# Moving the causal masks of an attention from TensorE to VectorE and GpSimd

**Trace summary.** How to read it: one execution, slowest core, us unless ns; L and a number is a source line. 1 busy time by engine, 2 the same in 40 slices (tenths; PEclk the granted TensorE clock), 3 DMA queues, 4 the chain that set the end, 5 groups by cost and what they waited for, 6 DMA issues and landing times. The chain is left out here.

```text
span 2640.9 us, 51776 instructions
## 1 busy us (share of the span) xinstructions
PE 2452.5 (93%) x19976; PEld 1476.1 (56%) x19976; DVE 1905.4 (72%) x3690; ACT 1478.6 (56%) x2662; POOL 1035.5 (39%) x1004
## 2 busy tenths in 40 slices
PE   6899999999999999999977999679999997999999
PEld 4467676766767666676753444442232234566665
DVE  5778878778786788768867665547899975765544
ACT  3466666667676676666764443313567775533322
POOL 2255645556464565645754666400011003410000
PEclk8899999999999999999988999775999998999999
DMA  3000000000000000000016446220000001522121
GB/s 112 1 12 7 11 8 2 11 8 11 7 12 1 7 12 8 11 1 8 12 37 145 125 125 134 71 96 1 1 25 25 2 1 43 168 82 65 60 73 49
DMA packets 51835, 105.05 MB, mean 40 GB/s; under 512 B 9288, under 2 KB 13512, under 8 KB 51592
## 3 DMA queue, kind: packets, MB, share of 16 engines
q1 hardware_dynamic: 50376, 100.96, 13.4%
q0 software_dynamic: 1216, 0.79, 0.1%
HBM read 94.84 MB, written 6.68 MB: 38 GB/s over the span
## 5 line engine op out<-in xcount | busy, mean ns | idle before, releaser
L559 POOL TENSOR_TENSOR a_p_lo<-a_p,a_p_hi 128x512 f16<-128x512 f32 (+3 forms) x640 | 651.1, 1024 | 581.7 <-ACT a_p_hi L715 577.9
L714 ACT ACTIVATE a_p<-a_s 128x512 f32<-128x512 f32 (+3 forms) x640 | 360.1, 563 | 214.3 <-DVE a_s L792 213.2
L792 DVE TENSOR_TENSOR a_s<-a_ps_s,a_neg_rows 128x512 f32<-128x512 f32 (+3 forms) x640 | 385.7, 603 | 125.9 <-PE a_ps_s L633 79.6
L646 PE MATMUL a_ps_z<-a_v_hi,a_p_hi 128*128 128x129 f16 x2176 | 397.5, 220 | 3.4 <-DVE a_zn L802 3.4
L648 PE MATMUL a_ps_z<-a_v_hi,a_p_lo 128*128 128x129 f16 x2176 | 397.3, 220 | 0.0
L647 PE MATMUL a_ps_z<-a_v_lo,a_p_hi 128*128 128x128 f16 x2176 | 396.7, 219 | 0.0
L1871 DVE TENSOR_REDUCE a_partial<-a_ps_m 128x1 f32<-128x512 f32 (+3 forms) x640 | 346.4, 602 | 43.7 <-PE a_ps_m L1795 21.2
L1852 ACT ACTIVATE a_p<-a_ps_s 128x1024 f32<-128x1024 f32 (+3 forms) x320 | 267.9, 896 | 165.6 <-PE a_ps_s L1822 165.3
L766 DVE TENSOR_REDUCE a_partial<-a_ps_aux 128x1 f32<-128x512 f32 (+3 forms) x640 | 360.1, 598 | 0.0
L715 ACT ACTIVATE a_p_hi<-a_s 128x512 f16<-128x512 f32 (+3 forms) x640 | 354.2, 553 | 0.0
L646 PEld LDWEIGHTS a_ps_z<-a_v_hi,a_p_hi 128*128 128x128 f16 x2176 | 212.7, 98 | 38.1 <-DVE a_zn L802 11.3
(11 more groups left out here) (347 smaller groups left out, 5411.9 us busy)
## 6 DMA issues: line engine op xcount, KB each, us to landing
f_cw<-cw SPq DMA_DIRECT2D x160, 256.0 KB, 4.0
w_stage<-in_f_chunks SPq DMA_DIRECT2D x25, 384.0 KB, 3.1
wa_stage_odd<-in_w_odd SPq DMA_DIRECT2D x10, 640.0 KB, 3.9
f_experts<-in_f_experts SPq DMA_DIRECT2D x8, 512.0 KB, 9.2
f_cw<-cw SPq DMA_DIRECT2D x16, 224.0 KB, 3.1
wa_stage_even<-in_w_even SPq DMA_DIRECT2D x9, 384.0 KB, 3.0
set_wmod<-in_wmod SPq DMA_DIRECT2D x2, 1536.0 KB, 8.9
f_cw<-cw SPq DMA_DIRECT2D x16, 192.0 KB, 2.9
```

The lines of the kernel that those rows point to most:

```text
L559: nc.gpsimd.tensor_tensor(p_lo[:, u % PR, c:QB], p32[:, u % EB, c:QB], p_hi[:, u % PR, c:QB], ALU.subtract).then_inc(p_lo_ready, 1)
L646: nc.tensor.matmul(z[:, 0:P + 1], p_hi[:, u % PR, q], v_hi[v][:, kt, 0:P + 1], start=(kt == 0 and t % 2 == 0), stop=False)
L714: nc.scalar.activation(p32[:, u % EB, c:QB], s32[:, u % SR, c:QB], ACT.Exp, scale=scale)
L792: nc.vector.tensor_tensor(s32[:, u % SR, c:QB], ps_s[:, u % SB, c:QB], neg_rows[:, h % 2, qb * QB + c:(qb + 1) * QB], ALU.add).then_inc(s_ ...
```

**Timings so far.**

- median of 3 runs: 2636.79 us (2635.36 to 2638.35)
- profiled execution: 2642.68 us, span 2640.9 us
- 200 to 300 us: busy PE, DVE, ACT, POOL: 96.78, 81.89, 66.53, 56.80 us of 100, granted clock 1.00
- 600 to 700 us: 98.80, 77.84, 69.84, 55.54 us of 100, granted clock 1.00
- 1300 to 1400 us (the attention ends): 80.51, 63.93, 63.21, 51.69 us of 100, granted clock 0.88
- DVE, 512 columns: reduction (L766), addition (L792): 678 ns, 683 ns in the mean
- ACT, 512 columns: exponentials (L714, L715): 627 ns, 616 ns in the mean

**Reference program.**

```python
q = jnp.einsum('bsd,hed->bhse', x, W_Q)
k = jnp.einsum('bsd,hed->bhse', x, W_K)
v = jnp.einsum('bsd,hed->bhse', x, W_V)
scores = jnp.einsum('bhse,bhme->bhsm', q, k) * scale
causal = jnp.triu(jnp.ones((seq_len, seq_len), dtype=bool), k=1)
scores = jnp.where(causal, jnp.float32(-1000000000.0), scores)
pattern = jax.nn.softmax(scores, axis=-1)
z = jnp.einsum('bhsm,bhme->bhse', pattern, v)
out = jnp.einsum('bhse,hde->bsd', z, W_O)
```

**Change tried.** The mask matmul behind each diagonal MAX and S product goes. For the maxima, DVE's reduction over a diagonal block becomes an instruction that adds a mask tile and takes the maximum, with the sum written to a spare tile. For the scores, Pool adds the mask to a copy of the negative maxima for each diagonal unit, four pieces for each BCAST (steps ROWS), and DVE's SUB reads that copy in those units.

```diff
-    start += prep(0) + [("COMBINE", 0)] + [("BCAST", 0, b) for b in range(NB)]
+    start += prep(0) + [("COMBINE", 0)] + [(kind, 0, b) for b in range(NB) for kind in ("BCAST", "ROWS")]
...
                 if u >= len(UNITS) - NB:
-                    steps.append(("BCAST", h + 1, u - (len(UNITS) - NB)))
+                    b = u - (len(UNITS) - NB)
+                    steps += [("BCAST", h + 1, b), ("ROWS", h + 1, b)]
...
+        causal = m.sb("causal", [P, QB])
+        summed = m.sb("summed", [P, TPB, QB], BF16)
+        ahead = m.sb("ahead", [P, QB])
+        own_rows = m.sb("own_rows", [P, NB, sum(OWN_COLS)])
...
+                elif kind == "ROWS":
+                    b = s[2]
+                    pool.wait_ge(t_free, at(place["BCAST", h, b], "T") + 2)
+                    if h > 0:
+                        pool.wait_ge(s_read, at(place["S", h - 1, UNITS.index((b, TPB * (b + 1) - 1))], "S") + 1 + SB)
+                    for t in range(TPB):
+                        to = own_rows[:, b, sum(OWN_COLS[:t]):sum(OWN_COLS[:t + 1])]
+                        nc.gpsimd.tensor_tensor(to, neg_rows[:, h % 2, b * QB + t * P:(b + 1) * QB], ahead[:, 0:OWN_COLS[t]],
+                                                ALU.add).then_inc(rows_masked, 1)
...
-                    nc_last = nc.tensor.matmul(bank[:, 0:n], q_hi[:, h % 2, qt * P:(qt + 1) * P],
-                                               k_hi[:, h % 2, kb * QB:kb * QB + n], start=True, stop=not diagonal)
-                    if diagonal:
-                        nc_last = nc.tensor.matmul(bank[:, n - P:n], ident_bf[:], mask_q[:], start=False, stop=True)
-                    nc_last.then_inc(aux_filled, 1)
+                    nc.tensor.matmul(bank[:, 0:n], q_hi[:, h % 2, qt * P:(qt + 1) * P],
+                                     k_hi[:, h % 2, kb * QB:kb * QB + n], start=True, stop=True).then_inc(aux_filled, 1)
...
-                    diagonal = kt >= TPB * qb
-                    last = nc.tensor.matmul(out, k_lo[:, h % 2, keys], q_hi[:, h % 2, q], start=False, stop=not diagonal)
-                    if diagonal:
-                        last = nc.tensor.matmul(ps_s[:, u % SB, c:c + P], ident_bf[:], mask_t[:], start=False, stop=True)
-                    last.then_inc(s_filled, 1)
+                    nc.tensor.matmul(out, k_lo[:, h % 2, keys], q_hi[:, h % 2, q], start=False, stop=True).then_inc(s_filled, 1)
...
-                    nc.vector.tensor_reduce(partial[:, qt, kb:kb + 1], ps_aux[:, n % AB, 0:cols], AX_X, ALU.max).then_inc(aux_free, 1)
+                    if kb < qt // TPB:
+                        nc.vector.tensor_reduce(partial[:, qt, kb:kb + 1], ps_aux[:, n % AB, 0:cols], AX_X, ALU.max).then_inc(aux_free, 1)
+                    else:
+                        if qt >= TPB or h > 0:
+                            hb, qtb = (h, qt - TPB) if qt >= TPB else (h - 1, NT - TPB + qt)
+                            dve.wait_ge(aux_free, at(place["MAX", hb, qtb, qtb // TPB], "AUX") + 1 + AB)
+                        nc.vector.tensor_tensor_reduce(out=summed[:, qt % TPB, 0:cols], in0=ps_aux[:, n % AB, 0:cols], in1=causal[:, QB - cols:QB],
+                                                       scale=1.0, scalar=LOWEST, op0=ALU.add, op1=ALU.max,
+                                                       accum_out=partial[:, qt, kb:kb + 1]).then_inc(aux_free, 1)
...
-                    nc.vector.tensor_tensor(s32[:, u % SR, c:QB], ps_s[:, u % SB, c:QB],
-                                            neg_rows[:, h % 2, qb * QB + c:(qb + 1) * QB], ALU.add).then_inc(s_read, 1)
+                    t = kt - TPB * qb
+                    rows = neg_rows[:, h % 2, qb * QB + c:(qb + 1) * QB]
+                    if t >= 0:
+                        dve.wait_ge(rows_masked, TPB * at(place["ROWS", h, qb], "M") + t + 1)
+                        rows = own_rows[:, qb, sum(OWN_COLS[:t]):sum(OWN_COLS[:t + 1])]
+                    nc.vector.tensor_tensor(s32[:, u % SR, c:QB], ps_s[:, u % SB, c:QB], rows, ALU.add).then_inc(s_read, 1)
```

More of the change, by code:

```diff
@@ L304 @@
 UNITS = [(qb, kt) for qb in range(NB) for kt in range(TPB * (qb + 1))]
+OWN_COLS = [QB - t * P for t in range(TPB)]
 MAXES = [(qt, kb) for qt in range(NT) for kb in range(qt // TPB + 1)]
@@ L383 @@
 STREAMS = {"S": "S", "QK": "AUX", "V": "AUX", "MAX": "AUX", "WO": "AUX", "ZTURN": "T", "BCAST": "T",
-           "ZNORM": "Z", "SPLIT": "W", "COMBINE": "C", "VCOPY": "VC"}
+           "ZNORM": "Z", "SPLIT": "W", "COMBINE": "C", "VCOPY": "VC", "ROWS": "M"}
 HI_STREAM = {"QK": "HI", "V": "HI"}
@@ L460, in attention0_phase @@
         ps_aux = m.ps("ps_aux", [P, AB, QB])
-        const_ready = m.sem("const_ready")
+        const_ready, rows_masked = m.sem("const_ready"), m.sem("rows_masked")
         w_loaded = [m.sem("w_loaded_even"), m.sem("w_loaded_odd")]
@@ L529, in _ @@
             nc.gpsimd.memset(partial[:], LOWEST).then_inc(const_ready, 1)
+            nc.gpsimd.memset(causal[:, 0:QB - P], 0.0).then_inc(const_ready, 1)
+            nc.gpsimd.tensor_copy(causal[:, QB - P:QB], mask_q[:]).then_inc(const_ready, 1)
+            nc.gpsimd.memset(ahead[:, P:QB], 0.0).then_inc(const_ready, 1)
+            nc.gpsimd.tensor_copy(ahead[:, 0:P], mask_t[:]).then_inc(const_ready, 1)
+            pool.wait_ge(const_ready, 8)
             nc.gpsimd.tensor_scalar(gate64[:], gate_row, WO_SCALE, None, ALU.mult).then_inc(gated, 1)
@@ L599, in step @@
                         pe.wait_ge(aux_hi, at(hi_place["QK", h, "Q", qt // TPB], "HI") + 1)
-                    diagonal = kb == qt // TPB
                     n = min(QB, (qt + 1) * P - kb * QB)
-                    nc_last = nc.tensor.matmul(bank[:, 0:n], q_hi[:, h % 2, qt * P:(qt + 1) * P],
-                                               k_hi[:, h % 2, kb * QB:kb * QB + n], start=True, stop=not diagonal)
-                    if diagonal:
-                        nc_last = nc.tensor.matmul(bank[:, n - P:n], ident_bf[:], mask_q[:], start=False, stop=True)
-                    nc_last.then_inc(aux_filled, 1)
+                    nc.tensor.matmul(bank[:, 0:n], q_hi[:, h % 2, qt * P:(qt + 1) * P],
+                                     k_hi[:, h % 2, kb * QB:kb * QB + n], start=True, stop=True).then_inc(aux_filled, 1)
                 elif kind == "WO":
@@ L738, in _ @@
             dve.sem_inc(s_read, SB)
-            dve.wait_ge(const_ready, 4)
+            dve.wait_ge(const_ready, 8)
             def step(s, at, i):
```

**Forecast.** TensorE, 97 to 98% busy, was taken to set the pace in the first attention; -26 us saved, +40 at head boundaries and +5 at the first head gave +19 us, so 2656 us, range 2612 to 2688.

**After the run.** The edit hardly moved the run time (+0.5%).

The changed kernel is slower: median 2654.69 us (2652.14 to 2656.42) beside 2637.43 us (2635.36 to 2638.35) for the kernel before. The measured ratio is 1.005 with a 95% interval of 1.0033 to 1.0067, so 13 us, between 9 and 18; the two medians differ by 17 us, a ratio of 1.0065. The profiled execution took 2656.19 us.

A forecast was written before the change was run, and what follows sets the result against it.

The forecast's parts named there:

- The cause it named: At each head's end Pool does four sets of masked rows between its last four units' remainders, which TensorE then awaits.
- its two large terms: In the first attention: 26 us gained from TensorE's mask matmuls, about 40 us lost over 15 head boundaries.
- Size of the hold-up: TensorE standing still at head ends: 1.5 us, near 3 without V preparation, some 8 at the last; about 40 us.
- Pool's burst: At a head's end, four sets of 3.3 to 3.4 us and four remainders, from 818.8 to about 835.5 us.
- TensorE's arrival: TensorE wants the head's last remainder five units later, near 834 us, an estimate.
- Size of the saving: 512 mask matmuls leaving TensorE in the first attention, 0.06 us each, 31 us at most; 26 us counted as gained.
- The wait ahead of the rough products: TensorE already stands 22.3 us there, mostly for DVE, so part of the maxima's half of the saving is waited away.
- DVE priced at nothing: DVE trades a 678 ns reduction for an add with a maximum; its plain add takes 683 ns, so no cost.
- The first head, 5 us: The first head's four sets of masked rows precede its first remainder on Pool, which adds 5 us.

**Why the prediction was right.**

The prediction was 19 us more (2656 us). Measured: 2654.69 us, a ratio of 1.005 (1.0033 to 1.0067), which is 13 us more, and 17 by the two medians. The cause it named holds. That the sum came out so near is luck: its two large terms were both too big and offset each other. In the attention they measured a hold-up of 23 us and a saving of 11, which is the 12 us (1340.4 against 1328.6) that the attention grew.

**Main cause: shown.** Pool gets four sets of masked rows of 3.06 us each at the end of every head, between the remainders of that head's last four units, and works through sets and remainders for 15.1 us in one piece. TensorE's product with V, five units behind, waits for the last of those remainders: 12.7 us in all in the changed kernel, where it had not waited for Pool before. With the same sets spread over the following head the kernel took 2629.92 us, 0.9956 of the kernel before (the attention 1323.6 us, 5 less than before; the other 6 us lie outside it, unexplained), and TensorE's product with V never waited for Pool; with the sets at the head's end and nothing else changed but the scores' masks it took 2656.91 us, 1.006 of before.

**A second way, which the prediction hadn't seen.** A long series of Pool instructions without a gap also stops some instructions of DVE until it ends. At the seven head ends where the next head prepares no V, DVE's copy of V took 2.14 us instead of 1.36, and TensorE waited 0.45 us more for the addition behind it. With the sets spread, two such stops in the last head (a subtraction of DVE took 4.66 and 2.93 us, 0.68 where Pool does nothing) cost TensorE 5 us. DVE's 512-column additions, which read PSUM, are not slowed: 684 ns in the changed kernel, 683 before.

**Size of the hold-up: 23 us, predicted 40.** It was reckoned as 1.5 us for each of the seven head ends where the next head prepares V, near 3 where it doesn't, and 8 at the last head. Measured: nothing where V is prepared (such a head, from its first copied maxima to the next head's, takes 0.80 us less than before, with the sets at the head's end as well as with the sets spread), 2.1 us where it isn't (1.5 us longer than before against 0.6 shorter with the sets spread; in it TensorE's wait of 0.94 us for the remainder and the 0.45 us by way of DVE), and 8.1 at the last head (its first score product is 3.5 us late, its thirteenth 11.6). What was mis-sized is Pool's burst: sets of 3.3 to 3.4 us were priced in, with a supplement for float32 output, and four of them with the four remainders reckoned at 16.7 us; they take 15.1, since a set takes 3.06 us and consecutive instructions overlap a little. A burst that ends 1.6 us earlier takes away the whole wait of one kind of head end and part of the other. TensorE's arrival, the less certain of the two instants, was put 15.2 us behind the moment when Pool is free; against 15.1 us of burst that gives no wait where V is prepared, as measured.

At the last head, whose units are short since nothing is prepared, the waits are the longest, as the timeline of TensorE in the changed kernel shows, three products in a row:

```profile
1317.12 0.23 PE L659 MATMUL a_ps_z<-a_v_hi,a_p_hi 128*128 128x129 f16 x1 [2.05 <-POOL a_p_lo L580]
1320.75 0.29 PE L659 MATMUL a_ps_z<-a_v_hi,a_p_hi 128*128 128x129 f16 x1 [2.78 <-POOL a_p_lo L580]
1324.15 0.29 PE L659 MATMUL a_ps_z<-a_v_hi,a_p_hi 128*128 128x129 f16 x1 [1.29 <-POOL a_p_lo L580]
```

The granted clock fell to its lower level for about 10 us shortly behind these waits (its mean is 0.78 from 1320 to 1340 us, where the kernel before had 1.00). That cost nothing here: from the head's fifth unit on the remainders on Pool are 11.6 us late, before that stretch, in it and behind it.

**Size of the saving: 11 us, predicted 26.** At 0.06 us each, the 512 masks hold TensorE 31 us. With the bursts spread, a head is 0.80 us shorter where V is prepared and 0.6 us where it isn't: 10 to 11 us in all. With only the maxima's masks moved the kernel took 2637.45 us, a ratio of 0.9991 (0.9982 to 0.9999), and a head was 0.2 us shorter, some 3 of the 15 us that these masks held TensorE. The wait ahead of the rough products of 512 columns, nearly all of it for DVE, grew from 22.3 to 28.1 us, about half of the 12 us that went missing. The prediction saw that wait and took only 5 us off for it; the step that failed is to take the wait before as the measure of what will be lost. In the stretches where DVE runs without a gap, most of what TensorE saved turned into waiting. The scores' masks were counted in full, 15 us, and gave about 8; what became of the rest is not shown.

**DVE priced at nothing: right.** Its new instruction takes 681 ns for 512 columns where the reduction took 678, and put in alone, beside TensorE's masks, it left the kernel at 2638.5 us, 0.9994 of before (0.9984 to 1.0004). The 81 ns of reading the accumulator, which the prediction hadn't seen, overlap the next instruction.

**The first head, 5 us: wrong, and small.** This term priced the four sets that precede the first head's first remainder. That remainder ends only 1 us later than before (108.69 against 107.73 us), and TensorE's score products there are no later at all: TensorE's first product with V starts at 113.56 us, well behind that remainder.

**Open.** Beyond the attention the kernels' code is the same, and yet the time of the second layer's attention goes from 443 to 450 us in the traces, the shortest with the highest granted clock (0.90) and the longest with the lowest (0.87). With one trace of each kernel it stays open whether this belongs to the kernel or would differ from run to run.

**What to carry to other kernels.**

Work moved off the busiest engine is paid for by when the receiving engine has to do it: ask for each burst which result waits behind it in that engine's queue and how many units later the busiest engine wants that. Here the same sets on Pool made the attention 12 us longer in one place, and in another it came out 5 us shorter than before. Ask also which instructions of a third engine stand still while that engine works: here a DVE subtraction of 0.68 us took 4.66. And what is taken from the busiest engine ahead of a wait for another engine is worth little while that wait lasts: 3 of 15 us here.

**What the runs showed of the hardware.**

DVE's reading of its accumulator is an instruction of its own in the trace (247 of them between 80 and 1500 us, 81 ns each), but it starts with the instruction behind it (in the kernel with this instruction beside TensorE's masks, both at 805.00 us) and adds next to nothing to DVE's busy time (791.9 us there against 791.3 before, over the same 1000 us). That a result kept in the accumulator is fetched by a separate read is what the Trainium skill states in "Vector Engine (DVE) Microarchitecture Reference", section "State that persists across instructions"; it gives no price for that read, and the trace does.

On Pool an addition of a float16 and a float32 operand into float32 costs what the subtraction into float16 does: 1167 and 1177 ns for 512 columns. DVE's addition with one operand in PSUM is no slower beside it (684 ns, 683 in the kernel before). DVE's subtraction with both operands in SBUF is: it took 0.68 us alone, and 4.66 and 2.93 us where it started inside a series of Pool instructions without a gap, ending 0.55 and 0.56 us behind the last of them. DVE's copy of 2048 float16 columns within SBUF did the same: 0.68 us alone, 2.14 us beside such a series in the changed kernel, ending 0.56 us behind it. The Trainium skill's page "SBUF — State Buffer", section "SBUF: two separate sides", says that against GpSimd only those DVE instructions block that have two SBUF inputs or a 2-port mode; the trace agrees for this addition, and for the subtraction with two SBUF operands.
